# DeepFM on eight cores: the result laid along one partition by identity products, instead of down the partitions

## The chip, the cores and the metric

The kernel runs on the 8 cores of one Trainium2 chip, each core on an eighth of the batch. All cores run the same program and exchange nothing. The time is the device time in microseconds (us) of the slowest core. "Faster" and "slower" are meant against the median of the runs of the kernel before.

## The reference

A DeepFM recommender: 2048 samples, 26 sparse features with tables of 12500 rows of 64, and 13 dense features. In short:

```python
sparse_emb = emb_tables[feat, sparse_idx]                 # (2048, 26, 64)
emb = concatenate([(dense @ Wd)[:, None, :], sparse_emb], axis=1)
first = dense @ Wld + bld + lin_tables[feat, sparse_idx].sum(axis=1, keepdims=True)
sum_e = emb.sum(axis=1)
second = 0.5 * (sum_e * sum_e - (emb * emb).sum(axis=1)).sum(axis=1, keepdims=True)
h = relu(emb.reshape(2048, -1) @ W1)                      # 1728 -> 1024
h = relu(h @ W2)                                          # -> 512
h = relu(h @ W3)                                          # -> 256
y = bias + first + second + h @ Wout                      # (2048, 1)
```

All is float32. `bias + first + second` is called shallow below, `h @ Wout` deep.

## The kernel before

A core has 256 samples, in two tiles t = 0, 1 of 128 (`P`) samples, one to a partition. GpSimd gathers the embedding rows by indirect DMA, two features at a time: 13 chunks for each tile, 26 steps in all. PE transposes each chunk, ACT and DVE split it in a rounded part and a rest, and PE multiplies it with the split `W1`. Beside the chunks of tile 1, the kernel does layers 2 and 3 of tile 0. Behind the last chunk only tile 1 is left: relu and transposes of layer 1, layer 2 (`layer2_second`, line 564), `transpose2(1, 0)` and `transpose2(1, 1)` (line 575: the two halves of the second hidden layer), and `layer3(1, 0)`, `layer3(1, 1)` (line 587). Every engine works through its own program in order; semaphores join them. The order is written out by hand.

The end of tile t on DVE is `layer4(t)`: one instruction at line 418 takes the relu of layer 3 times `Wout` and sums along the row into `deep[:, t:t+1]`, a column of 128 partitions, and a 128x1 add at line 422 joins it to `shallow[:, t:t+1]`, which `fm_out(t)` (lines 403 to 409) has made earlier. The result `y` is 128 partitions by 2. SP waits for both columns and sends them in one DMA (line 209), in which each partition gives 8 bytes. Sample `2p + t` lies in tile t on partition p, so that those 8 bytes are next to each other in the output. Line 80 is the end of the program; SP comes to it behind the wait for `s_out`.

Names in the profile: `hidden` is `hidden1` or `hidden2`, `h_t` is `h1_t` or `h2_t`, `w_all` is `w3_all`, `late` and `acc` and `tp` are PSUM tensors (`acc` is `acc1`).

Of the kernel before, what the change touches and what calls it, by code (L numbers as in the profile page):

```python
# [5 lines left out]
F32 = mybir.dt.float32  # L6
# [3 lines left out]
ALU = mybir.AluOpType  # L10
# [3 lines left out]
P = 128  # L14
CORES = 8
BATCH, FEATURES, VOCAB, DIM, ND = 2048 // CORES, 26, 12500, 64, 13
H1, H2, H3 = 1024, 512, 256
TILES = BATCH // P
ROW = DIM + 1
AUG = ND + 2  # L20
# [55 lines left out]
FM_SUM, FM_Y = 2, 4  # L76


def deepfm(nc, table, idx, dense_t, dense_w, w1, w2, w3, out):
    with ExitStack() as ctx:  # L80
        def sb(name, shape, dt):
            return ctx.enter_context(nc.sbuf_tensor(name, shape, dt))

        def sem(name):
            return ctx.enter_context(nc.semaphore(name))
# [15 lines left out]
        ident = sb("ident", [P, P], F32)  # L101
# [19 lines left out]
        sum_sq = sb("sum_sq", [P, TILES], F32)  # L121
        shallow = sb("shallow", [P, TILES], F32)
        deep = sb("deep", [P, TILES], F32)
        y = sb("y", [P, TILES], F32)

        acc1 = ctx.enter_context(nc.psum_tensor("acc1", [P, TILES, HALVES, BANK], F32))
        late = ctx.enter_context(nc.psum_tensor("late", [P, 2, BANK], F32))
# [17 lines left out]
        s_t1, s_h1a, s_h1v = sem("h1_transposed"), sem("h1_copied_act"), sem("h1_copied_dve")  # L145
        s_l2, s_r2a, s_r2v = sem("l2_done"), sem("relu2_act"), sem("relu2_dve")
        s_t2, s_h2a, s_h2v = sem("h2_transposed"), sem("h2_copied_act"), sem("h2_copied_dve")
        s_shallow = sem("shallow_chain")
        s_l3, s_deep, s_y, s_out = sem("l3_done"), sem("deep_ready"), sem("y_ready"), sem("out_landed")

        def xt(s):
            at = s // 2 % (PLACES // 2) * P
            return tp[:, s % 2, at:at + P]

# [5 lines left out]
        def piece2_t(t, r):  # L162
            return acc1[:, 0, r, 0:PIECE] if t == 0 else tp[:, r, 0:PIECE]
# [7 lines left out]
        def acc3_of(t):  # L171
            return acc3[:, 0:H3] if t == 0 else acc1[:, 1, 0, 0:H3]
# [18 lines left out]
        @block.sync  # L191
        def _(sp):
            sp.dma_start(raw_idx[:, :, :], idx.rearrange("(p t) f -> p t f", t=TILES)).then_inc(s_idx, 16)
            for j, (u0, u1) in enumerate(W1_PARTS):
                if u1 > STAGES:
                    sp.wait_ge(s_whi, u1 - STAGES)
                    sp.wait_ge(s_wlo, u1 - STAGES)
                at = u0 % STAGES
                sp.dma_start(stage[:, at:at + u1 - u0, :],
                             w1[:, u0 * H1:u1 * H1].rearrange("p (u n) -> p u n", n=H1)).then_inc(s_w1[j], 16)  # L200
            for j in range(K2 // KPU):
                k0, k1 = KPU * j, KPU * (j + 1)
                sp.wait_ge(s_t, W2_BEHIND[j])
                sp.dma_start(w2_sb[:, k0:k1, :],
                             w2[:, k0 * H2:k1 * H2].rearrange("p (k n) -> p k n", n=H2)).then_inc(s_w2[j], 16)
            sp.wait_ge(s_t, W3_BEHIND)
            sp.dma_start(w3_all[:, :], w3).then_inc(s_w3, 16)
            sp.wait_ge(s_y, TILES)
            sp.dma_start(out.rearrange("(p t) o -> p (t o)", t=TILES), y[:, :]).then_inc(s_out, 16)
            sp.wait_ge(s_out, 16)  # L210

        @block.gpsimd
# [23 lines left out]
        def _(act):  # L236
# [16 lines left out]
            def x_step(s):  # L253
                act.wait_ge(s_t, s + 1)
                if s >= XRING:
                    act.wait_ge(*step_done(s - XRING))
                nc.scalar.activation(x_hi[:, s % XRING, :], xt(s), ACT.Copy).then_inc(s_xhi, 1)  # L257
# [71 lines left out]
        def _(dve):  # L329
# [16 lines left out]
            def x_step(s):  # L346
                dve.wait_ge(s_xhi, s + 1)
                rest(x_lo[:, s % XRING, :], xt(s),
                     x_hi[:, s % XRING, :].bitcast(F32)).then_inc(s_xlo, 1)
# [32 lines left out]
            def copy2(t):  # L382
                dve.wait_ge(s_t2, Q2 * t + 2)
                nc.vector.tensor_copy(h2_t[:, t, 2:4, :],
                                      piece2_t(t, 1).rearrange("p (k n) -> p k n", n=P)).then_inc(s_h2v, 1)
# [26 lines left out]
            def layer4(t):  # L412
                dve.wait_ge(s_l3, t + 1)
                if t == 0:
                    dve.wait_ge(s_w3, 16)
                else:
                    dve.wait_ge(s_deep, t)
                nc.vector.scalar_tensor_tensor(products[:, :], acc3_of(t), 0.0, wo[:, :], ALU.max, ALU.mult,
                                               accum_out=deep[:, t:t + 1]).then_inc(s_deep, 1)
                dve.wait_ge(s_deep, t + 1)  # L420
                dve.wait_ge(s_shallow, FM_Y * (t + 1))
                nc.vector.tensor_tensor(y[:, t:t + 1], deep[:, t:t + 1], shallow[:, t:t + 1],
                                        ALU.add).then_inc(s_y, 1)

            nc.vector.memset(part[:, 0:PARTS + 1:PARTS, 0:ROW], 0.0).then_inc(s_zero, 1)
            dve.wait_ge(s_feature, 1)
# [32 lines left out]
            relu2(1)  # L459
            copy2(1)  # L460
            layer4(1)

        @block.tensor
        def _(pe):
# [65 lines left out]
            def transpose1(t, q):  # L530
                if t == 0:
                    pe.wait_ge(s_r1a, Q1 // 2)
                    pe.wait_ge(s_r1v, Q1 // 2)
                elif q < Q1 // 2:
                    pe.wait_ge(s_r1a, Q1 // 2 * t + q + 1)
                else:
                    pe.wait_ge(s_r1v, Q1 // 2 * t + q - Q1 // 2 + 1)
                    pe.wait_ge(s_h2a, 1)
                    pe.wait_ge(s_h2v, 1)
                for k in range(2):  # L540
                    at = q * PIECE + k * P
                    last = nc.tensor.transpose(piece1_t(t, q)[:, k * P:(k + 1) * P], hidden1[:, at:at + P],  # L542
                                               ident[:, :])
                last.then_inc(s_t1, 1)
# [8 lines left out]
            def layer2_first(k):  # L553
                h1_ready(0, k)
                if k % KPU == 0:
                    pe.wait_ge(s_w2[k // KPU], 16)
                last = nc.tensor.matmul(acc2[:, :], h1_t[:, k, :], w2_sb[:, k, :], start=k == 0, stop=k == K2 - 1)  # L557
                if k == K2 - 1:
                    last.then_inc(s_l2, 1)

            def layer2_second(r):
                for k in range(K2):
                    h1_ready(1, k)
                    last = nc.tensor.matmul(acc2_half(1, r), h1_t[:, k, :],  # L564
                                            w2_sb[:, k, r * PIECE:(r + 1) * PIECE], start=k == 0, stop=k == K2 - 1)
                last.then_inc(s_l2, 1)

            def transpose2(t, r):
                if r == 0:
                    pe.wait_ge(s_r2a, t + 1)  # L570
                else:
                    pe.wait_ge(s_r2v, t + 1)
                for k in range(2):
                    at = r * PIECE + k * P
                    last = nc.tensor.transpose(piece2_t(t, r)[:, k * P:(k + 1) * P], hidden2[:, at:at + P],  # L575
                                               ident[:, :])
                last.then_inc(s_t2, 1)

            def layer3(t, r):
                if r == 0:  # L580
                    pe.wait_ge(s_h2a, t + 1)
                else:
                    pe.wait_ge(s_h2v, t + 1)
                if t == 0 and r == 0:
                    pe.wait_ge(s_w3, 16)
                for k in (2 * r, 2 * r + 1):
                    last = nc.tensor.matmul(acc3_of(t), h2_t[:, t, k, :], w3_sb[:, k, :], start=k == 0,  # L587
                                            stop=k == K3 - 1)
                if r == Q2 - 1:
                    last.then_inc(s_l3, 1)  # L590

            def beside(s):
                if s == S_HIDDEN1:
                    for q in range(Q1):
                        transpose1(0, q)
                if S_LAYER2 <= s < S_LAYER2 + K2:
                    layer2_first(s - S_LAYER2)
                if s == S_RELU2:
                    for r in range(Q2):
                        transpose2(0, r)  # L600
                if s == S_LAYER3:
                    for r in range(Q2):
                        layer3(0, r)
# [18 lines left out]
            layer2_second(0)  # L622
            layer2_second(1)
            transpose2(1, 0)
            transpose2(1, 1)
            layer3(1, 0)
            layer3(1, 1)


# [44 lines left out]
```

## Time and profile before

| | |
|---|---|
| median of 3 runs | 108.36 us (107.37 to 108.39) |
| the profiled execution | 107.95 us |
| its span, slowest core (core 1) | 106.2 us |
| spans of the eight cores | 100.2 to 106.2 us |
| busy share of core 1: PE, POOL, ACT, DVE | 67%, 61%, 42%, 39% |
| DMA queue q1 (SP's): packets | 1872 |

The profile follows one execution. The span runs from the first to the last instruction of a core; 107.95 - 106.2 = 1.75 us of the execution's time lies around it. Busy shares are means over the whole span and say little here, as the change touches the last few microseconds. That end of the program is read in the timeline and in the chain of waits.

### The profile page before, as it was taken

The numbers are of one execution on the slowest core, as the hardware profiler recorded it, in microseconds if no ns is written. First come the engines' busy times: TensorE is split into PE (matmuls) and PEld (weight loads), VectorE is DVE, ScalarE is ACT, GpSimd is POOL, SyncE is SP. The second block draws the span as 40 slices with busy tenths as digits, with TensorE's granted clock in tenths as the row PEclk, the third lists the DMA queues.
The fourth block names the chain that finished last, engine by engine and source line by source line (L and its number), as shares of the span: only waits on it lengthen the run. The fifth ranks groups of instructions, "written<-read, shape, count | busy, mean of one in ns | idle before, by whom it ended". The sixth has DMA issues, their size and how long they took to land.

```text
span 106.2 us, 1014 instructions; the slowest of 8 cores (100.2 to 106.2 us)
## 1 busy us (share of the span) xinstructions
PE 71.4 (67%) x284; PEld 50.4 (47%) x284; DVE 41.5 (39%) x84; ACT 44.2 (42%) x92; POOL 64.9 (61%) x83
## 2 busy tenths in 40 slices
PE   0007059944666668629599999588754899999830
PEld 0005037722434456416377666444441788788710
DVE  0101657776465553518238440012210363660320
ACT  3102999967888582825139711013010242411100
POOL 3479888888888888887588888888893000000000
PEclk9999999999999999985999999999999999999998
DMA  1899977999696629822777329421322000000000
GB/s 21 115 219 351 314 271 14 386 136 343 230 230 229 198 19 121 320 35 27 15 238 201 21 16 215 87 25 18 25 24 29 4 0 0 0 0 0 0 0 0
DMA packets 3601, 11.94 MB, mean 112 GB/s; under 512 B 1326, under 2 KB 1356, under 8 KB 2572
## 3 DMA queue, kind: packets, MB, share of 16 engines
q1 hardware_dynamic: 1872, 10.12, 28.0%
q0 software_dynamic: 1664, 1.73, 21.3%
q10 hardware_dynamic: 60, 0.02, 0.2%
q8 instruction: 2, 0.03, 0.1%
q14 instruction: 3, 0.02, 0.1%
HBM read 11.87 MB, written 0.00 MB: 112 GB/s over the span
## 4 chain that ended last, share of the span: by engine, by line
PE 35%; POOL 29%; DMA 18%; issue 12%; DVE 1%; ACT 0%; POOLq 0%; DVEq 0%
POOL emb L231 22%; DMA emb<-table,rows 16%; PE acc L497 16%; POOL fill L228 7%; PE late L564 7%; PE tp L493 4%; PE late L557 3%; DMA raw_idx<-idx 2%; PE acc L587 2%; PE late L587 2%; PE acc L542 1%; PE tp L542 0%; PE tp L575 0%; PE acc L575 0%; DVE hidden L380 0%
## 5 line engine op out<-in xcount | busy, mean ns | idle before, releaser
L231 POOL DMA_INDIRECT emb<-table,rows x52 | 49.4, 950 | 13.7 <-issue 9.9
L497 PE MATMUL acc<-w_hi,x_hi 128*128 128x512 f32 x52 | 20.1, 463 | 7.2 <-ACT x_hi L257 3.8
L257 ACT ACTIVATE x_hi<-tp 128x128 fp32r<-128x128 f32 x26 | 6.9, 274 | 36.7 <-PE tp L493 29.7
L340 DVE TENSOR_TENSOR x_lo<-tp,x_hi 128x128 fp32r<-128x128 f32 x26 | 7.5, 290 | 32.6 <-issue 18.3
L493 PE MATMUL tp<-ident,emb 128*128 128x128 f32 x26 | 8.3, 317 | 14.8 <-DMA emb<-table,rows 13.3
L497 PE MATMUL acc<-w_lo,x_hi 128*128 128x512 f32 x52 | 18.0, 423 | 0.0
L497 PE MATMUL acc<-w_hi,x_lo 128*128 128x512 f32 x52 | 17.5, 412 | 0.0
L228 POOL MEMSET fill<- 128x600 f32 x24 | 14.7, 614 | 1.5 <-PE tp L493 1.5
L264 ACT ACTIVATE w_hi<-stage 128x1024 fp32r<-128x1024 f32 x14 | 14.7, 1048 | 0.0
L493 PEld LDWEIGHTS tp<-ident,emb 128*128 128x128 f32 x26 | 3.9, 151 | 22.1 <-DMA emb<-table,rows 14.9
L497 PEld LDWEIGHTS acc<-w_hi,x_hi 128*128 128x128 f32 x52 | 8.8, 205 | 11.7 <-issue 5.7
L497 PEld LDWEIGHTS acc<-w_hi,x_lo 128*128 128x128 f32 x52 | 10.6, 203 | 2.6
L497 PEld LDWEIGHTS acc<-w_lo,x_hi 128*128 128x128 f32 x52 | 10.5, 204 | 2.5 <-issue 0.2
L340 DVE TENSOR_TENSOR w_lo<-stage,late 128x1024 fp32r<-128x1024 f32 x7 | 8.5, 1221 | 5.0 <-ACT late L263 2.5
L340 DVE TENSOR_TENSOR w_lo<-stage,acc 128x1024 fp32r<-128x1024 f32 x7 | 8.6, 1221 | 3.9 <-issue 2.5
L557 PE MATMUL late<-w_sb,h_t 128*128 128x512 f32 x16 | 8.2, 591 | 0.0
L359 DVE TENSOR_REDUCE part<-emb 128x130 f32<-128x520 f32 (+1 forms) x8 | 7.1, 887 | 0.3 <-issue 0.3
L263 ACT ACTIVATE late<-stage 128x1024 fp32r<-128x1024 f32 x7 | 7.2, 1022 | 0.0
L263 ACT ACTIVATE acc<-stage 128x1024 fp32r<-128x1024 f32 x7 | 7.2, 1022 | 0.0
L564 PE MATMUL late<-w_sb,h_t 128*128 128x256 f32 x32 | 7.1, 379 | 0.0
L467 PE MATMUL tp<-dense,dw 15*128 15x256 f32 x2 | 1.2, 710 | 7.9 <-DMA dense<-dense_t 7.9
L564 PEld LDWEIGHTS late<-w_sb,h_t 128*128 128x128 f32 x32 | 6.0, 190 | 0.8
(63 smaller groups left out, 49.4 us busy)
## 6 DMA issues: line engine op xcount, KB each, us to landing
stage<-w SPq DMA_DIRECT2D x6, 1024.0 KB
w_sb<-w SPq DMA_DIRECT2D x2, 1024.0 KB
stage<-w SPq DMA_DIRECT2D x2, 512.0 KB, 7.6
emb<-table,rows POOLq DMA_INDIRECT x52
w_all<-w SPq DMA_DIRECT2D x1, 640.0 KB
raw_idx<-idx SPq DMA_DIRECT2D x1, 26.0 KB, 2.4
dw<-dense_w ACTq DMA_DIRECT2D x1, 7.6 KB, 1.9
dense<-dense_t ACTq DMA_DIRECT2D x1, 15.0 KB, 6.4
```

The lines of the kernel that those rows point to most:

```text
L228: pool.memset(fill[:, :], 0.0).then_inc(s_fill, 1)
L231: pool.indirect_dma_start(out=emb[:, t, c, f * ROW:(f + 1) * ROW], out_offset=None, in_=table[:, :], in_offset=bass.IndirectOffsetOnAxis(a ...
L257: nc.scalar.activation(x_hi[:, s % XRING, :], xt(s), ACT.Copy).then_inc(s_xhi, 1)
L263: nc.scalar.activation(rounded(u).bitcast(F32R), stage[:, u % STAGES, :], ACT.Copy).then_inc(s_whp, 1)
L264: nc.scalar.activation(w1_hi[:, u, :], stage[:, u % STAGES, :], ACT.Copy).then_inc(s_whi, 1)
L340: return nc.vector.tensor_tensor(lo, whole, hi, ALU.subtract)
L359: nc.vector.tensor_reduce(part[:, 1 + b, :], emb[:, t, c0:c1, :].rearrange("p c d -> p d c"), AX.X, ALU.add).then_inc(s_sums, 1)
L493: nc.tensor.transpose(xt(s), emb[:, t, c, EMB], ident[:, :]).then_inc(s_t, 1)
L497: return nc.tensor.matmul(acc1[:, t, half, :], x[:, s % XRING, :], w[:, UNIT_OF[c], half * BANK:(half + 1) * BANK], start=start, stop=stop ...
L557: last = nc.tensor.matmul(acc2[:, :], h1_t[:, k, :], w2_sb[:, k, :], start=k == 0, stop=k == K2 - 1)
L564: last = nc.tensor.matmul(acc2_half(1, r), h1_t[:, k, :], w2_sb[:, k, r * PIECE:(r + 1) * PIECE], start=k == 0, stop=k == K2 - 1)
L587: last = nc.tensor.matmul(acc3_of(t), h2_t[:, t, k, :], w3_sb[:, k, :], start=k == 0, stop=k == K3 - 1)
```

## The change

The result is no longer kept down the partitions. `y` becomes one partition by 256, and its 256 numbers are made on PE: four products `y_row`, each with a 128x1 column (`shallow` or `deep` of a tile) as the stationary operand and the 128x128 identity as the moving one, so that the column comes out as a row of 128 on partition 0 of a PSUM bank. The product of `shallow` starts a sum and that of `deep` is added to it, in place of DVE's 128x1 add. DVE then copies the 1x256 row to SBUF (`rows_out`), and SP sends it in one DMA. Three of the four products stand between `transpose2(1, 0)` and `transpose2(1, 1)`; the fourth, of tile 1's `deep`, is behind layer 3. For the row to be in the order of the output, tile t now takes samples `128t + p`; the host lays out the dense inputs and the indices in that order, in arrays of the same shape.

```diff
-        y = sb("y", [P, TILES], F32)
+        y = sb("y", [1, BATCH], F32)
...
+        yrow = acc1[0:1, 1, 1, 0:BATCH]
...
-            sp.wait_ge(s_y, TILES)
-            sp.dma_start(out.rearrange("(p t) o -> p (t o)", t=TILES), y[:, :]).then_inc(s_out, 16)
+            sp.wait_ge(s_y, 1)
+            sp.dma_start(out.rearrange("b o -> o b"), y[:, :]).then_inc(s_out, 16)
             sp.wait_ge(s_out, 16)
...
                 nc.vector.scalar_tensor_tensor(products[:, :], acc3_of(t), 0.0, wo[:, :], ALU.max, ALU.mult,
                                                accum_out=deep[:, t:t + 1]).then_inc(s_deep, 1)
-                dve.wait_ge(s_deep, t + 1)
-                dve.wait_ge(s_shallow, FM_Y * (t + 1))
-                nc.vector.tensor_tensor(y[:, t:t + 1], deep[:, t:t + 1], shallow[:, t:t + 1],
-                                        ALU.add).then_inc(s_y, 1)
+            def rows_out():
+                dve.wait_ge(s_yrow, 1)
+                nc.vector.tensor_copy(y[:, :], yrow).then_inc(s_y, 1)
...
             layer4(1)
+            rows_out()
...
+            def y_row(t, part_of):
+                if part_of is shallow:
+                    pe.wait_ge(s_shallow, FM_Y * (t + 1))
+                else:
+                    pe.wait_ge(s_deep, t + 1)
+                last = nc.tensor.matmul(yrow[:, t * P:(t + 1) * P], part_of[:, t:t + 1], ident[:, :],
+                                        start=part_of is shallow, stop=part_of is deep)
+                if t == TILES - 1 and part_of is deep:
+                    last.then_inc(s_yrow, 1)
...
             transpose2(1, 0)
+            y_row(0, shallow)
+            y_row(0, deep)
+            y_row(1, shallow)
             transpose2(1, 1)
             layer3(1, 0)
             layer3(1, 1)
+            y_row(1, deep)
...
-    x = np.concatenate([a["r_dense"], ones], axis=1).reshape(CORES, P, TILES, AUG)
-    dense_t = x.transpose(0, 3, 2, 1).reshape(CORES, AUG, BATCH)
+    x = np.concatenate([a["r_dense"], ones], axis=1).reshape(CORES, TILES, P, AUG)
+    dense_t = x.transpose(0, 3, 1, 2).reshape(CORES, AUG, BATCH)
...
-    idx = a["r_sparse_idx"].reshape(CORES, BATCH, FEATURES)
+    idx = a["r_sparse_idx"].reshape(CORES, TILES, P, FEATURES).transpose(0, 2, 1, 3).reshape(CORES, BATCH, FEATURES)
```

PE's program from the transposes of layer 1 of tile 1 to its end, before (one row is one kind of instruction, with its output's shape and its count):

```order
128 L542 MATMUL tp<-ident,hidden 128x128 x4
129 L542 MATMUL acc<-ident,hidden 128x128 x4
130 L564 MATMUL late<-w_sb,h_t 128x256 x16
131 L575 MATMUL tp<-ident,hidden 128x128 x4
132 L587 MATMUL acc<-w_all,h_t 128x256 x4
133 L80 UNCONDITIONAL_BRANCH
```

The same stretch of the changed kernel (its lines 545, 567, 578 and 590 are 542, 564, 575 and 587 of before; 601 is `y_row`):

```order
128 L545 MATMUL tp<-ident,hidden 128x128 x4
129 L545 MATMUL acc<-ident,hidden 128x128 x4
130 L567 MATMUL late<-w_sb,h_t 128x256 x16
131 L578 MATMUL tp<-ident,hidden 128x128 x2
132 L601 MATMUL acc<-ident,shallow 1x128
133 L601 MATMUL acc<-ident,deep 1x128
134 L601 MATMUL acc<-ident,shallow 1x128
135 L578 MATMUL tp<-ident,hidden 128x128 x2
136 L590 MATMUL acc<-w_all,h_t 128x256 x4
137 L601 MATMUL acc<-ident,deep 1x128
138 L80 UNCONDITIONAL_BRANCH
```

Three products part the two pairs of transposes, and a fourth closes PE's program. Nothing else on PE moves.

DVE's last instructions before (from `fm_out(1)` on):

```order
67 L407 TENSOR_TENSOR sq<-sum_sq,sq 128x1
68 L409 SCALAR_TENSOR_TENSOR shallow<-sq,linear 128x1
69 L380 TENSOR_SCALAR hidden<-late 128x256
70 L384 COPY h_t<-tp 128x256
71 L418 SCALAR_TENSOR_TENSOR products,deep<-acc,w_all 128x256
72 L422 TENSOR_TENSOR y<-deep,shallow 128x1
73 L80 UNCONDITIONAL_BRANCH
```

And in the changed kernel:

```order
66 L410 TENSOR_TENSOR sq<-sum_sq,sq 128x1
67 L412 SCALAR_TENSOR_TENSOR shallow<-sq,linear 128x1
68 L383 TENSOR_SCALAR hidden<-late 128x256
69 L387 COPY h_t<-tp 128x256
70 L421 SCALAR_TENSOR_TENSOR products,deep<-acc,w_all 128x256
71 L425 COPY y<-acc 1x256
72 L80 UNCONDITIONAL_BRANCH
```

The 128x1 add at the end is replaced by a 1x256 copy out of PSUM, and tile 0's add, further up, is gone.

## Rows read from the trace of the kernel before

**Rows 1.** The list of cores: span and mean granted TensorE clock.

```profile
core 1: 106.2 us, clock 0.980
...
core 5: 100.2 us, clock 0.949
```

**Rows 2.** Chain of work that ended last, core 1: start us, us, what.

```profile
92.09 6.92 PE late L564 x32
...
99.95 1.75 PE acc L587 x8
...
102.19 0.16 DVE y L422
```

**Rows 3.** Timeline of core 1, its end: start us, us, engine, line, what.

```profile
98.62 0.35 PEld L575 LDWEIGHTS tp<-ident,hidden 128*128 128x128 f32 x2
98.83 0.38 PE L575 MATMUL tp<-ident,hidden 128*128 128x128 f32 x2
99.03 0.42 DVE L380 TENSOR_SCALAR hidden<-late 128x256 f32<-128x256 f32 x1 [3.97 <-PE late L564]
...
99.51 0.44 PE L575 MATMUL tp<-ident,hidden 128*128 128x128 f32 x2 [0.30 <-DVE hidden L380]
...
99.79 1.90 PE L587 MATMUL acc<-w_all,h_t 128*128 128x256 f32 x8
99.99 0.42 DVE L384 COPY h_t<-tp 128x256 f32<-128x256 f32 x1 [0.53 <-PE tp L575]
101.72 0.42 DVE L418 SCALAR_TENSOR_TENSOR products<-acc,w_all 128x256 f32<-128x256 f32 x1 [1.31 <-PE acc L587]
102.07 0.08 DVE L418 DVE_READ_ACCUMULATOR products<-acc,w_all 128x1 f32 x1
102.19 0.16 DVE L422 TENSOR_TENSOR y<-deep,shallow 128x1 f32<-128x1 f32 x1
102.37 0.35 SPq L209 DMA_DIRECT2D y_out<-y  x1
```

**Rows 4.** Waits of SP's queue, core 1: us in total, times, longest.

```profile
SPq L209 <- DVE y L422: 39.9, 1, 39.9
...
SPq L80 <- DMA y_out<-y: 3.0, 1, 3.0
```

**Rows 5.** DMA issues, core 1: KB, median us to landing.

```profile
raw_idx<-idx SPq DMA_DIRECT2D x1, 26.0 KB, 2.4
dw<-dense_w ACTq DMA_DIRECT2D x1, 7.6 KB, 1.9
...
y_out<-y SPq DMA_DIRECT2D x1, 1.0 KB, 3.4
```

**Rows 6.** DMA issues of core 0, then of core 3, then of core 5.

```profile
y_out<-y SPq DMA_DIRECT2D x1, 1.0 KB, 2.8
...
y_out<-y SPq DMA_DIRECT2D x1, 1.0 KB, 3.7
...
dw<-dense_w ACTq DMA_DIRECT2D x1, 7.6 KB, 1.7
```

**Rows 7.** Groups by form on PE and its weight loads: xcount, busy us, mean ns.

```profile
L587 PE MATMUL acc<-w_all,h_t 128*128 128x256 f32 x8 | 1.9, 380 | 0.0
...
L587 PEld LDWEIGHTS acc<-w_all,h_t 128*128 128x128 f32 x8 | 1.4, 189 | 0.2
L575 PEld LDWEIGHTS tp<-ident,hidden 128*128 128x128 f32 x4 | 0.5, 140 | 0.6 <-DVE hidden L380 0.5
```

**Rows 8.** Groups by form on DVE.

```profile
L432 DVE COPY part<-tp 128x130 f32<-128x130 f32 x1 | 0.3, 293 | 0.0
```

**Rows 9.** Timeline of core 1, when the other columns are ready.

```profile
88.93 0.08 DVE L418 DVE_READ_ACCUMULATOR products<-late,w_all 128x1 f32 x1
...
94.90 0.16 DVE L409 SCALAR_TENSOR_TENSOR shallow<-sq,linear 128x1 f32<-128x1 f32 x1
```

**Rows 10.** Windows of core 1: busy us by engine, PEclk, DMA share, GB/s.

```profile
98.00:100.00 2.00, 1.70 (x10) 1.30 (x9) 0.43 (x2) 0.39 (x1) 0.00 (x0) 1.00 0.00 0
```

More of the change, by code:

```diff
@@ L147, in deepfm @@
         s_t2, s_h2a, s_h2v = sem("h2_transposed"), sem("h2_copied_act"), sem("h2_copied_dve")
-        s_shallow = sem("shallow_chain")
+        s_shallow, s_yrow = sem("shallow_chain"), sem("y_transposed")
         s_l3, s_deep, s_y, s_out = sem("l3_done"), sem("deep_ready"), sem("y_ready"), sem("out_landed")
```

## The prediction

> **What bounds the kernel now.** I read four views, in this order. First the list of cores: the slowest is core 1 with 106.2 us, while core 5 needs 100.2 [rows 1]. The difference arises in the gathers at the front, not in the stretch that the change touches, so I work with core 1 and ask only what happens to its end. Second the chain of work that ended last [rows 2]: it goes through layer 2 of tile 1 (6.92 us from 92.09), then layer 3 (from 99.95), then the 128x1 add that makes `y` (102.19). From there on only the output DMA is left. Third the timeline of that end [rows 3], to see who waits for whom: PE does the first pair of transposes from 98.83, stands until DVE has the other half's relu (99.03 + 0.42 = 99.45), does the second pair from 99.51 and layer 3 from 99.79 to 101.69; DVE reduces from 101.72, reads the sum out at 102.07 to 102.15, adds from 102.19 to 102.35, and SP issues at 102.37. Fourth SP's queue [rows 4] and the DMA issues [rows 5, 6]: SP has waited 39.9 us for that add, so it is never late itself, and then waits 3.0 us for the landing; from issue to landing the output takes 3.4 us on core 1, 2.8 on core 0 and 3.7 on core 3 (the eight cores lie between these two). 102.37 + 3.4 = 105.8, and 0.4 us later the span ends at 106.2. So everything between the last layer and the end is one serial chain, and each term below counts in full.
>
> **The landing (removed: 128 pieces of 8 bytes; added: one row of 1024 bytes).** The trace holds no small write to HBM other than this one, so I bound the new landing from both sides. Below: `dw`, a load of 15 rows of 516 bytes, lands in 1.9 us on core 1 [rows 5]. `raw_idx`, with 128 rows of 208 bytes and thus as many pieces as the output, lands in 2.4 [rows 5]. So the number of pieces alone, for loads, is worth some 0.5 us; the output, of 1 KB only, takes another 1.0 us on top of `raw_idx`, and its spread over the cores (0.9 us, [rows 6]) is larger than I would expect of a fixed path. I read this as the price of many writers with 8 bytes each in one kilobyte. Above: nothing changes, 3.4. I take 2.0, near `dw`, as its row count is nearest to the new transfer's. Gain 3.4 - 2.0 = 1.4 us, with ends 0 and 3.4 - 1.7 = 1.7 (`dw` on core 5, the fastest landing of any transfer [rows 6]).
>
> Here [rows 5, 6] show that this write takes longer than loads with as many pieces and more bytes. The Trainium skill, "DMA: Bandwidth & Descriptors", section Specifications, has a transfer below 512 bytes done as read-modify-write; by that rule the 8-byte pieces pay and a 1024-byte one does not, which speaks for the gain. The same page, section "Anatomy of one DMA", puts some 2.0 us of a DMA down to a fixed part, mostly the receipt of the write, that scales with nothing (its fit is for GpSimd's path). If all 3.4 us here were of that kind the sum would end at +1.0 instead of -0.4 us; that is the second rival below.
>
> **The last product and the copy (added on the path).** Before, from the end of the read-out (102.15) to SP's issue (102.37) it is 0.22 us: the add and two handovers [rows 3]. Now DVE hands to PE: 99.45 to 99.51 shows 0.06 us for that. PE, idle by then, loads the column and does one float32 product of 128 columns, which is two instructions (layer 3's four products are eight in [rows 3], a transpose is one). The nearest row is the second pair of 128-column transposes, two instructions from a standstill, 0.44 us [rows 3]. The stationary column has one number per partition instead of 128, which I count as no dearer to load; against that, layer 3's 0.38 us for the last 256 columns is not twice the transposes' time for 128, so a float32 product may be somewhat longer or shorter than a transpose. I keep 0.44 and allow 0.30 to 0.65. Then PE hands to DVE in 0.04 us (99.95 to 99.99), DVE copies 256 numbers from PSUM, and SP issues 0.02 us later. The copy is on one partition, but its length along the row is that of `h_t`'s copy, 0.42 us [rows 3]; that length is what counts shows in the 130-long copy, 293 ns, against 0.16 us for one number [rows 3, 8]. Sum 0.06 + 0.44 + 0.04 + 0.42 + 0.02 = 0.98 us, against 0.22: +0.76 us, with ends 0.6 and 1.0.
>
> **The three products in the middle.** Their inputs are long there: tile 0's `deep` is read out at 88.93 + 0.08 = 89.01, tile 1's `shallow` is written at 94.90 + 0.16 = 95.06 [rows 9], and the products come at about 99.1. So their waits hold nobody, and the only question is PE's time. What is queued behind them on PE is the second pair of transposes, and behind that layer 3, that is, the whole rest of the path. The cover is the time in which PE waits for DVE's relu. Layer 3's eight instructions of 256 columns take 1.90 us, of which 0.38 is the length of the last one [rows 3, 7]: (1.90 - 0.38) / 7 = 0.217 us from one to the next. Half the columns, half of that: 0.108 us, and six instructions make 0.65 us. Layer 3 began 0.28 us behind the start of the second pair (99.51 to 99.79), so the products can begin about 0.28 behind the start of the first: 98.83 + 0.28 = 99.11, and they free PE at 99.76. The second pair started at 99.51 before, so it is 0.25 us late. Behind it nothing absorbs this: ACT's `h_t` and DVE's copy (99.99 to 100.41) are ready, by the same shift, before layer 3 asks for them. Term: +0.25 us. Lower end 0, if the six fit in the 0.40 us from 99.11 to 99.51. Upper end: if each instruction costs what a full weight load costs, 189 ns [rows 7], six make 1.13 us and the delay is 0.73 us.
>
> No row of this trace has a load of a single column; [rows 7] show 189 ns in layer 3 and 140 ns in the transposes for 128 columns. The Trainium skill, "TensorE: Matmul & The Clock Gate", section LDWEIGHTS, lets a load take its number of columns over 1.2 GHz, by which a load of one column is next to nothing; by that rule the middle term stays at 0.25, by the full loads it is 0.73.
>
> **The edits that cost nothing.** The clock at this end is granted in full (1.00, that is 2.4 GHz [rows 10]), and more PE work there will not lower it on that account. Tile 0's add on DVE (0.16 us) is gone at 89 us, where DVE goes on to a block sum that nobody on the chain waits for. The new order of samples changes which table rows are fetched together, but indices are random either way; count and shape of gathers, of `raw_idx` and of `dense` are the same, so the front of the kernel has no cause to move, up or down. SP's issue itself took 0.35 us and is part of the 3.4.
>
> **The sum.** -1.4 + 0.76 + 0.25 = -0.39 us for the profiled execution: 107.95 becomes 107.56, and its span 106.2 becomes 105.8. That execution lies 0.41 us below the median of the three runs, so against 108.36 the forecast is 107.97, say 108.0 us, a change of 0.4%. A measurement of this kernel tells about 1% (1.08 us) from no change, so this would read as the same.
>
> **The rivals.**
> (a) Both PE terms are at their low ends and the landing at its low end: -1.7 + 0.6 + 0 = -1.1 us, 107.3. For it: single-column loads may be short and the products may overlap the transposes' drain. Against it: all three bounds at once.
> (b) The landing is set by the write's way to HBM and back and not by the pieces. Then the serial PE and DVE detour is paid for nothing: +0.76 + 0.25 = +1.01 with an unchanged landing, 109.4; with a landing as fast as core 0's 2.8 us, +0.4, 108.8. It decides from a landing of 3.4 - 1.01 = 2.4 us on: above that the kernel is slower than before. For it: no row shows a write of fewer pieces, and the two loads differ by only 0.5 us. Against it: 3.4 for 1 KB beside 2.4 for 26 KB.
> (c) The small products are bound by something other than columns (weight loads, or a fixed price of each instruction): the middle costs 0.73 and the last product 0.2 more, -1.4 + 0.96 + 0.73 = +0.3 us, 108.7. For it: PE's transposes, also small, start only 0.14 us apart by their weight loads. Against it: those load 128 columns.
> (d) The row is not sent as one piece. The access it is given is one row of 256 numbers, contiguous on both sides; were it cut to single numbers, 256 pieces would stand against 128 before, and the 1.4 us that I blame on pieces would double rather than vanish: +1.01 + 1.4 = +2.4 us, 110.8. Were it cut into 16 pieces of 64 bytes, the forecast holds.
>
> **How the numbers follow.** Chances: forecast 0.50 (own range 107.4 to 108.5), (a) 0.15, (b) 0.15, (c) 0.15, (d) 0.05. The 8-in-10 range takes the forecast, (c), most of (a) and the greater part of (b): 107.0 to 109.3. Faster by over 1% means below 107.28: half of (a) and a little of the forecast's edge, 0.12 in all. Slower by over 1% means above 109.44: (d) and a third of (b), 0.10. The rest, 0.78, is within 1%.
>
> **What would show it.** In the changed kernel's DMA issues, `y_out` should land in about 2.0 us with a narrower spread over the cores (right if 1.8 to 2.3; (b) if above 2.4). The timeline should show six instructions at line 601 from about 99.1 on this clock, 0.65 us long, and the second pair of transposes should start 0.93 us after the first (98.83 to 99.51, 0.68, before; 1.41 by (c)). From the end of the read-out to SP's issue there should be 0.98 us instead of 0.22. I would be wrong above all through the landing, the one term with no row of its own kind, and through a shift in the gathers at the front, which can move the slowest core by more than all of this.

## The result, and the profile after

The changed kernel took 104.80 us (median of 4 runs, 104.24 to 105.47) against 108.04 us of the kernel before (4 runs, 107.37 to 108.39): 3.1% faster, ratio 0.969 with an interval of 0.960 to 0.978. The forecast was 108.0 us, no change that can be measured, with a range of 107.0 to 109.3. Here and below the ratios are of undisturbed runs alone, which were few in places (2 of the changed kernel's 6 in experiment 5, 4 of the 22 of the kernel before in 7 and 9), and the medians are of all runs, so the two can differ by over 1%.

The slowest core is again core 1: 102.4 us against 106.2 [rows 1], 3.8 us less. The chain that ended last (start us, us, what) says how much of that lies in the stretch that the change touches:

```profile
89.52 6.91 PE late L567 x32
...
96.65 0.75 PE acc L601 x6
...
100.02 0.39 PE acc L601 x2
...
100.44 0.41 DVE y L425
```

Layer 2 of tile 1 starts at 89.52 us instead of 92.09 [rows 2]. 2.57 us of the 3.8 thus lie ahead of the stretch that the change was meant to touch, and 1.23 us in it. The timeline of core 1's end (start us, us, engine, line) answers to [rows 3]:

```profile
96.27 0.38 PE L578 MATMUL tp<-ident,hidden 128*128 128x128 f32 x2
96.47 0.42 DVE L383 TENSOR_SCALAR hidden<-late 128x256 f32<-128x256 f32 x1 [3.96 <-PE late L567]
96.58 0.09 PEld L601 LDWEIGHTS acc<-ident,shallow 128*1 128x1 f32 x2 [0.17 <-issue]
96.58 0.38 PE L601 MATMUL acc<-ident,shallow 128*1 128x128 f32 x2
...
96.80 0.38 PE L601 MATMUL acc<-ident,deep 128*1 128x128 f32 x2
...
97.01 0.38 PE L601 MATMUL acc<-ident,shallow 128*1 128x128 f32 x2
97.32 0.20 PEld L578 LDWEIGHTS tp<-ident,hidden 128*128 128x128 f32 x2 [0.22 <-issue]
97.33 0.44 PE L578 MATMUL tp<-ident,hidden 128*128 128x128 f32 x2
...
99.88 0.08 DVE L421 DVE_READ_ACCUMULATOR products<-acc,w_all 128x1 f32 x1
100.02 0.09 PEld L601 LDWEIGHTS acc<-ident,deep 128*1 128x1 f32 x2 [0.93 <-DVE products L421]
100.02 0.38 PE L601 MATMUL acc<-ident,deep 128*1 128x128 f32 x2 [0.53 <-DVE products L421]
100.44 0.41 DVE L425 COPY y<-acc 1x256 f32<-1x256 f32 x1 [0.47 <-PE acc L601]
100.88 0.32 SPq L212 DMA_DIRECT2D y_out<-y  x1
```

And the waits of SP's queue, with the packets of its DMA queue (answers to [rows 4] and [rows 5]):

```profile
SPq L80 <- DMA y_out<-y: 0.9, 1, 0.9
```

```profile
q1 hardware_dynamic: 1730, 10.12, 31.5%
```

Three things are to be read here. The two pairs of transposes start 1.06 us apart (96.27 to 97.33) instead of 0.68: the middle costs 0.38 us. From the read-out's end (99.96) to SP's issue (100.88) it is 0.92 us instead of 0.22: the last product and the copy cost 0.70. From SP's issue to the end of the span it is 102.4 - 100.88 = 1.5 us instead of 106.2 - 102.37 = 3.8: the landing gives back 2.3 us, of which SP's wait has 2.1 (3.0 to 0.9). -2.3 + 0.70 + 0.38 = -1.2 us. The queue's packets fell from 1872 to 1730, by 142: if the old output was 128 pieces and 16 marks of completion (144) and the new one a single piece and a single mark, that is exactly the difference, so the row did go out as one piece through one queue.

Two questions were open: whether the 2.57 us ahead of the change are its doing (the order of samples in the gathers), and what made the old landing so long.

### The profile page after: what moved, and what is told of

Same layout as the page of the kernel before. It is cut to its first block, busy times and chain, and to the rows that moved or that the text cites. A ratio compares the mean times of both kernels' runs of the same rounds, so it can differ in the third digit from the quotient of the medians.

```text
span 102.4 us, 1027 instructions; the slowest of 8 cores (99.0 to 102.4 us)
## 1 busy us (share of the span) xinstructions
PE 75.3 (74%) x292; PEld 53.3 (52%) x292; DVE 41.5 (41%) x83; ACT 44.3 (43%) x92; POOL 64.9 (63%) x83
## 3 DMA queue, kind: packets, MB, share of 16 engines
q1 hardware_dynamic: 1730, 10.12, 31.5%
## 4 chain that ended last, share of the span: by engine, by line
PE 55%; DMA 18%; POOL 13%; ACT 5%; issue 5%; another core or an unknown queue 1%; DVE 1%; ACTq 1%; POOLq 0%
PE acc L500 27%; DMA emb<-table,rows 13%; POOL emb L234 9%; PE late L560 8%; PE late L567 7%; DMA dense<-dense_t 5%; PE tp L496 4%; POOL fill L231 4%; ACT w_hi L267 2%; PE acc L590 2%; PE late L590 2%; PE tp L470 1%; PE acc L601 1%; ACT acc L266 1%
## 5 line engine op out<-in xcount | busy, mean ns | idle before, releaser
L500 PE MATMUL acc<-w_hi,x_hi 128*128 128x512 f32 x52 | 21.6, 495 | 3.9 <-ACT x_hi L260 2.7
L500 PE MATMUL acc<-w_lo,x_hi 128*128 128x512 f32 x52 | 18.6, 437 | 0.0
L500 PE MATMUL acc<-w_hi,x_lo 128*128 128x512 f32 x52 | 18.3, 431 | 0.4 <-DVE x_lo L343 0.4
L500 PEld LDWEIGHTS acc<-w_hi,x_hi 128*128 128x128 f32 x52 | 9.6, 225 | 9.3 <-ACT x_hi L260 4.6
L500 PEld LDWEIGHTS acc<-w_lo,x_hi 128*128 128x128 f32 x52 | 11.1, 217 | 2.6
L560 PE MATMUL late<-w_sb,h_t 128*128 128x512 f32 x16 | 9.0, 649 | 0.0
```

The costliest lines, as they stand in the source:

```text
L500: return nc.tensor.matmul(acc1[:, t, half, :], x[:, s % XRING, :], w[:, UNIT_OF[c], half * BANK:(half + 1) * BANK], start=start, stop=stop ...
```

## The experiments

For each kernel I give the median and, since cores 1 and 3 vary by several microseconds in any kernel (in 50 executions of the kernel before, core 1 from 101.8 to 110.1 us, core 0 from 100.6 to 104.2), a second number: the **quiet cores**, that is for each of the cores 0, 2, 4, 5, 6 and 7 its shortest span over the runs, and the mean of these six. For the kernel before it came out as 100.42, 100.43 and 100.27 us on three chips. The shortest of many runs lies lower than the shortest of few, and the kernel before has 17 runs beside 4 to 10 of the others in experiments 1 to 4. With each core's median in place of its shortest span, the differences to the kernel before are -0.95 us in experiment 1, -1.92 in 3, +1.09 in 4 and -0.73 in 5, so the ones below hold to some 0.2 us. The third is the time from SP's last issue to the end of the span, mean of the eight cores of the profiled run; for the kernel before it is 3.64 us (3.18 to 4.10), for the changed one 1.55 (1.52 to 1.59).

**1. The row, with the old order of samples.** The changed kernel with

```diff
-                nc.vector.tensor_copy(y[:, :], yrow).then_inc(s_y, 1)
+                nc.vector.tensor_copy(y[:, :].rearrange("o (p t) -> o t p", t=TILES),
+                                      yrow.rearrange("o (t p) -> o t p", p=P)).then_inc(s_y, 1)
```

and the host's old layout of `x` and `idx`.

> The row of products and the single 1 KB output, but the samples in the order of before (sample 2p + t in tile t); DVE's last copy puts the 256 numbers in place with a stride. The traces give the tail -2.2 (landing 3.4 to 1.2) + 0.7 (last product and copy) + 0.3 (three products in the middle) = -1.2 us; the whole kernel moved -3.2 us. Theory TAIL (all of the gain is in the output's end, the part beyond 1.2 us included): 104.8 us, as the changed kernel. Theory ORDER (the new order of samples makes the gathers of the slowest cores cheaper by some 2 us, the tail brings 1.2): 106.8 us. Theory SPREAD (the slowest core's front differs between executions, the order means nothing): 106.8 us too, and the changed kernel would not hold its 104.8.

106.15 us (6 runs) against 106.57 (17 runs) of the kernel before beside it, ratio 0.989 (0.978 to 1.001). The total does not tell the theories apart. Quiet cores 99.68 us, 0.74 less than before, landing 1.56.

**2. The order of samples alone.** The kernel before with the three changed lines on the host, and nothing else; its results come out in another order than the reference's.

> The kernel before with only the host's order of samples changed (sample 128t + p in tile t); the output is written as before, so it is in another order than the reference's. Theory ORDER: 106.0 us, 2 us faster than before, with the spans of cores 1 and 3 down to some 104. Theory TAIL and theory SPREAD: 108.0 us, same as before.

106.86 us (8 runs) against 106.57. Quiet cores 100.47 us, as before; cores 1 and 3 on the mean 104.4 and 104.5 us against 104.6 and 104.3. Theory ORDER falls: the gathers don't mind which samples go together.

**3. The landing alone.** `line` is one partition with 256 zeros; `y` is computed but not sent.

```diff
-            sp.wait_ge(s_y, TILES)
-            sp.dma_start(out.rearrange("(p t) o -> p (t o)", t=TILES), y[:, :]).then_inc(s_out, 16)
+            sp.wait_ge(s_y, TILES + 1)
+            sp.dma_start(out.rearrange("b o -> o b"), line[:, :]).then_inc(s_out, 16)
```

> The kernel before, with its last DMA replaced: SP waits for the same add, but then sends 256 zeros from one partition as one row of 1024 bytes (the results y are not sent). No products, no copy, old order of samples. This prices the landing alone. By the trace of the changed kernel (0.32 us of issue and 0.9 of waiting against 3.4) it should be 2.2 us faster than before, 105.8 us. Theory TAIL, with a gain beyond what the trace shows: 103.9 us. If the landing were no cheaper than I predicted, 2.0 us, it would be 106.6.

103.74 us (4 runs) against 106.57, ratio 0.978 (0.967 to 0.989). Quiet cores 98.55 us, 1.87 less than before; landing 1.54 us. By the ratio that is 2.3 us, beside the 2.2 expected. The row is worth 1.9 us on a quiet core, whose old landing was 3.5 us on the mean, and more on cores 1 and 3, where three traces with the old output show 3.8 to 4.1.

**4. The detour alone.** The changed kernel's products and copy, with the old order, but SP sends `down`, a 128x2 tile of zeros:

```diff
-            sp.dma_start(out.rearrange("b o -> o b"), y[:, :]).then_inc(s_out, 16)
+            sp.dma_start(out.rearrange("(p t) o -> p (t o)", t=TILES), down[:, :]).then_inc(s_out, 16)
```

> The products and the copy of the changed kernel, old order of samples, but SP then sends a separate 128x2 tile of zeros as 128 pieces of 8 bytes as before (the results are not sent). This prices the detour alone: all theories +1.0 us, 109.0 us (0.7 for the last product and copy, 0.3 for the three in the middle). If instead it is no slower than before, the detour is not on the path that sets the time.

108.54 us (10 runs) against 106.57, ratio 1.007 (0.998 to 1.017), so the total alone doesn't settle it. The quiet cores do: 101.55 us, +1.13, beside +1.08 that the timelines give. Landing 3.66 us, as before. On the quiet cores the parts add up: -1.87 + 1.13 = -0.74, and kernel 1, which has both, shows -0.74; by medians it is -1.92 + 1.09 = -0.83 beside -0.95, so that they meet to the hundredth is luck.

**5. The changed kernel again.**

> The changed kernel once more, beside the kernel before on one chip. In the first four kernels the six cores other than 1 and 3 repeat well: the mean of each one's fastest span is 100.42 us for before, 98.55 with the row DMA alone, 101.55 with the detour alone and 99.68 with both, while cores 1 and 3 vary by some 2 us at their front. Theory SPREAD (the change is worth -1.9 of landing and +1.1 of detour, and the rest of the 3.2 us measured first was the fronts of cores 1 and 3): 0.75 us faster than before, so some 105.8 against 106.6, ratio 0.993. Theory ORDER or TAIL: the 3% of the first measurement come again, 103.4 us.

106.05 us (6 runs) against 106.94 (11 runs), ratio 0.978 (0.969 to 0.988). Quiet cores 99.75 us, 0.68 less than before, as theory SPREAD has it. The ratio fits neither theory well: 0.993 lies outside its interval, and the 3% did not come again. The traces show how far the fronts move by themselves. In kernels whose front is that of the kernel before (before, 2, 3 and three of 6), the timelines of cores 1 and 3 have `layer2_second` of tile 1 begin between 87.7 and 91.9 us, and in the two traces of the changed kernel between 89.2 and 90.9; on core 2 it is 86.8 to 87.5 in every kernel. All executions of the study together: kernel before 106.97 us (55 runs, the first four included, 104.65 to 111.92), changed kernel 105.30 (its 4 and these 6, 103.95 to 106.75). That is 1.7 us or 1.6%, about half of what the first measurement showed. The chips have different shares in the two medians.

**6. What makes the old landing long.** Three kernels like kernel 3 (zeros sent, no products), but from 16 partitions, in pieces of 64, 8 and 16 bytes; and a fourth in which only the last 32 numbers go out at the end, as 16 pieces of 8 bytes. Each was profiled in one execution:

```diff
-            sp.dma_start(out.rearrange("b o -> o b"), line[:, :]).then_inc(s_out, 16)
+            sp.dma_start(out.rearrange("(k n j) o -> n k (j o)", n=16, j=2),
+                         line[:, :].rearrange("n (k j) -> n k j", j=2)).then_inc(s_out, 16)
```

(this is the one with 8 bytes; j=4 gives 16 bytes, and 64 bytes are `"(n k) o -> n (k o)"` with n=16.)

> As the row DMA alone (old order, old add, zeros sent instead of y), but from 16 partitions with 64 bytes each. Theory PIECES (the 3.4 us come of many pieces of 8 bytes): one piece for each of 16 queues, SP waits about 0.9 us as with the single row. Theory QUEUES (the landing grows with how many DMA queues write into one kilobyte, whatever the size): SP waits some 2.5 to 3.3 us, as with 128 pieces.

> As the last one, from 16 partitions, but each partition's 64 bytes go out as 8 pieces of 8 bytes, interleaved with the other partitions' in the output. Theory PIECES: as before, SP waits 2.5 to 3.3 us. Theory PARTITIONS (what costs is the reading from 128 partitions): about 1 us.

> As the version with 128 pieces of 8 bytes from 16 partitions, but 64 pieces of 16 bytes, four to a queue. If the price goes by the number of pieces in a queue (1 piece 1.0 us of waiting, 8 pieces 2.2 to 2.8): some 0.2 us for each further piece, 1.6 us. If a piece below some size is dear whatever their number: 2.2 us or more.

> What makes 128 pieces of 8 bytes dear, their size or their number? The row of 1024 zeros is cut in two: 224 numbers go out at the start of the kernel (14 partitions, 64 bytes each), and only the last 32 at the end, from 16 partitions with 8 bytes each: 16 pieces of 8 bytes, one to a queue. From SP's issue to the end of the span: 1.71 us with 16 pieces of 64 bytes, 1.77 with 64 of 16, 3.2 with 128 of 8. Theory SIZE (a write of 8 bytes is dear by itself): 3 us or more. Theory NUMBER (eight of them behind each other in a queue, or 128 writers in one kilobyte, are dear): 1.7 to 2.0 us.

| output at the end | packets of q1 | issue to end of span, mean of 8 cores |
|---|---|---|
| 1 piece of 1024 bytes, one partition (3) | 1730 | 1.54 us |
| 16 of 64, 16 partitions | 1760 | 1.71 |
| 16 of 8, 16 partitions | 1788, with the part sent early | 1.72 |
| 64 of 16, 16 partitions | 1808 | 1.77 |
| 128 of 8, 16 partitions | 1872 | 3.22 |
| 128 of 8, 128 partitions (before) | 1872 | 3.64 |

SP's waits of the slowest core show the same, first for 64 pieces of 16 bytes, then for 128 of 8 from 16 partitions:

```profile
SPq L80 <- DMA y_out<-line: 1.0, 1, 1.0
```

```profile
SPq L80 <- DMA y_out<-line: 2.5, 1, 2.5
```

Neither the partitions read from (16 are nearly as slow as 128; theory PARTITIONS) nor the size of a piece by itself (16 pieces of 8 bytes are as fast as 16 of 64) nor the number of queues (by the packets, 16 marks of completion in every row but the first; theory QUEUES) makes the difference. Theory SIZE falls. Theory NUMBER holds in so far as eight pieces in a queue are slow and one is fast, but it is no even price for each piece: four of 16 bytes are as fast as one, where 1.6 us of waiting or at least 2.2 had been expected and 1.0 was measured. Whether 64 pieces of 8 bytes would be fast was not tried, so number and size can't be told apart between the last two steps.

**7. The products behind layer 3.** The changed kernel with only the three products moved:

```diff
             transpose2(1, 0)
-            y_row(0, shallow)
-            y_row(0, deep)
-            y_row(1, shallow)
             transpose2(1, 1)
             layer3(1, 0)
             layer3(1, 1)
+            y_row(0, shallow)
+            y_row(0, deep)
+            y_row(1, shallow)
             y_row(1, deep)
```

> The changed kernel with only the three products moved behind layer 3. If the pause there (0.53 us until DVE's product is read out) takes them: -0.38 us against the changed kernel, the quiet cores' fastest spans 99.3 us on the mean, of which the split copy of the last version then has -0.12. If they push the last product back: 99.4 to 99.6 us.

105.03 us (12 runs) against 107.00 (22 runs), ratio 0.996 (0.987 to 1.005), unclear. Quiet cores 99.28 us, 0.4 less than the changed kernel on the mean. The transposes are 0.68 us apart again, and from read-out to issue it is 0.97 us instead of 0.92 (core 1): the pause takes the products but for some 0.05 us.

**8. The same with the row's halves apart.** Tile 0's half in the bank of `acc3`, copied by ACT; DVE copies 128 numbers:

```diff
+        yrow = [late[0:1, 1, PIECE:PIECE + P], acc1[0:1, 1, 1, 0:P]]
...
-                nc.vector.tensor_copy(y[:, :], yrow).then_inc(s_y, 1)
+                nc.vector.tensor_copy(y[:, P:], yrow[1]).then_inc(s_y, 1)
...
+            act.wait_ge(s_yrow, 1)
+            nc.scalar.activation(y[:, 0:P], yrow[0], ACT.Copy).then_inc(s_y, 1)
```

> The changed kernel with the three products moved behind layer 3, where PE waits for DVE's product anyway (0.53 us idle), and with tile 0's half of the row in another PSUM bank and copied by ACT, so that DVE's last copy has 128 numbers instead of 256. The traces of the changed kernel give -0.38 us for the middle (1.06 to 0.68 us between the pairs of transposes) and -0.12 for the copy (0.41 to 0.29), if six instructions of 0.108 us fit in the pause: -0.5 us against the changed kernel, 1.25 us faster than before, 105.3 us. A rival: the products don't fit in the pause and push the last one back by 0.1 to 0.3 us, then -0.2 to -0.4.

105.46 us (6 runs) against 106.94 (11 runs), ratio 0.989 (0.982 to 0.996); quiet cores 99.15 us. Its timeline on core 1, from the read-out on:

```profile
100.84 0.08 DVE L423 DVE_READ_ACCUMULATOR products<-acc,w_all 128x1 f32 x1
...
101.03 0.38 PE L603 MATMUL acc<-ident,deep 128*1 128x128 f32 x2
101.45 0.28 DVE L427 COPY y<-acc 1x128 f32<-1x128 f32 x1 [0.53 <-PE acc L603]
101.76 0.32 SPq L212 DMA_DIRECT2D y_out<-y  x1
```

The copy is 0.28 us and read-out to issue 0.84. With the middle back at 0.68 us this is 0.46 us less on the path than in the changed kernel; the quiet cores show 0.5 to 0.6. The totals don't show it: the changed kernel beside it on the same chip had 106.05 us and a ratio of 0.978, no worse than this one's 0.989.

**9. No products at all: four pieces of 128 bytes.**

```diff
-                nc.vector.tensor_tensor(y[:, t:t + 1], deep[:, t:t + 1], shallow[:, t:t + 1],
+                nc.vector.tensor_tensor(y[:, t, 0:1], deep[:, t:t + 1], shallow[:, t:t + 1],
                                         ALU.add).then_inc(s_y, 1)
+                dve.wait_ge(s_y, t + 2)
+                nc.vector.transpose(y_t[:, t, :], y[:, t, :]).then_inc(s_yt, 1)
...
+            for t in range(TILES):
+                sp.wait_ge(s_yt, t + 1)
+                sp.dma_start(out[t * P:(t + 1) * P, :].rearrange("(b j) o -> b (j o)", j=32),
+                             y_t[0:P:32, t, :]).then_inc(s_out[t], 16)
```

> The order of samples of the change, but no products on PE: DVE adds deep and shallow as before, into column 0 of a 128x32 tile of zeros, and one DVE transpose of its four 32x32 blocks lays 32 results along each of the partitions 0, 32, 64 and 96. Each tile is sent by itself, in 4 pieces of 128 bytes; tile 0's goes out long before the end. Theory PIECES: SP waits about 0.9 us at the end as with one row, and the detour is one DVE instruction, 0.2 to 0.3 us with its handover, instead of 1.1: the mean of the quiet cores' fastest spans 98.55 + 0.25 = 98.8 us (before 100.4, changed kernel 99.7), the whole 1.6 us faster than before, 105.2 against 106.8. Theory ONE ROW (only a single piece is cheap): SP waits 2 us or more and it is no faster than the changed kernel.

105.49 us (9 runs) against 107.00 (22 runs), ratio 0.992 (0.984 to 1.000). Quiet cores 99.22 us, 0.4 more than expected. The timeline of core 3, the slowest:

```profile
99.33 0.08 DVE L423 DVE_READ_ACCUMULATOR products<-acc,w_all 128x1 f32 x1
99.44 0.16 DVE L429 TENSOR_TENSOR y<-deep,shallow 128x1 f32<-128x1 f32 x1
99.64 0.21 DVE L432 STREAM_TRANSPOSE y_t<-y 128x32 f32<-128x32 f32 x1
99.88 0.51 SPq L212 DMA_DIRECT2D y_out<-y_t  x1
```

The detour is what it should be, 0.47 us from read-out to issue (0.25 more than the add alone). But the issue takes 0.51 us instead of 0.32, and from issue to the end it is 1.99 us, not 1.54. Theory ONE ROW falls as well, but 0.45 of the gain goes there; why this DMA, with a partition step of 32, is slower to issue was not followed up. SP's wait for this landing is 1.0 us.

## Why the prediction was wrong

**The order of the times**, that is the chain behind layer 2, was read rightly: every term counted in full, and on the quiet cores the parts tried alone add up to the whole.

**The landing, -1.4 us, is the term that failed.** It measured -2.3 us on core 1 (3.8 to 1.5 from issue to end; as issue and landing alone, the prediction's own terms, 3.4 to 1.2) and -1.9 on the quiet cores, outside my own lower bound of -1.7. The reading behind it, that many 8-byte pieces in one kilobyte are the price, stood (kernels 3 and 6; whether size or number, between 64 pieces of 16 bytes and 128 of 8, is open), but I took `dw`'s 1.9 us [rows 5] for what any small DMA needs. A load of 15 rows at the start of the kernel is no floor for one row written at its end: that takes 0.32 us to issue and 0.9 to wait. The trace held no row nearer to it, and a bound from a row of another kind should have been left open below. Of the two rules of the Trainium skill, "DMA: Bandwidth & Descriptors", sections Specifications and "Anatomy of one DMA", that were weighed there, the one on transfers under 512 bytes pointed the right way, but 16 pieces of 64 and of 8 bytes land 0.2 us behind one of 1024 (the kernels of 6), so the runs don't show such a price as a matter of size alone; the fixed 2.0 us of the other, which the page fits for GpSimd's path, is more than the whole of this landing took from issue on (1.2 us).

**The last product and copy, +0.76 us:** +0.70. The load of a single column and the product together took 0.38 us, not 0.44.

**The middle, +0.25 us:** +0.38. The six instructions came at 0.108 us each as worked out (96.58, 96.80, 97.01: 0.21 to 0.22 for two). What I left out are the seams: the first product's load stands 0.17 us behind the transposes' loads, and the second pair's load 0.22 us behind the products', both put down to issue, though DVE's relu was there since 96.89. The products began 0.03 us later than forecast, and the second pair 0.10 us after the 0.65 us of the products were over. The groups of single-column loads and of their products (busy us, mean ns) are these:

```profile
L601 PEld LDWEIGHTS acc<-ident,shallow 128*1 128x1 f32 x4 | 0.3, 82 | 0.2 <-issue 0.2
```

```profile
L601 PE MATMUL acc<-ident,shallow 128*1 128x128 f32 x4 | 0.8, 272 | 0.0
```

82 ns for a load of one column stand against 140 and 189 for one of 128 [rows 7]. That is the direction of the rule cited from the Trainium skill, "TensorE: Matmul & The Clock Gate", though far from in proportion to the columns; rival (c), with loads as dear as full ones, falls.

**The level, 108.36 us, was taken as steady to 1%, and this is what carried the time out of the range.** The chain gives -1.2 us on core 1, so with the right terms the forecast would have been 107.1, still far above 104.8. The other 2 us of the measured difference lie ahead of that stretch. Kernel 2 shows that the order of samples is not their cause: it moves neither the total nor the quiet cores. That the rest of the change isn't either is argued, not shown: on core 2 `layer2_second` of tile 1 starts at 86.9 and 87.3 us in the changed kernel's traces and at 86.9 to 87.2 in those with the front of before, and on cores 1 and 3 it moves by 4 us among the latter (experiment 5), but the second pair of kernels side by side still differed by 2.2% in its ratio (0.9 us by medians). The time is that of the later one of cores 1 and 3 in 49 of 50 executions of the kernel before, and those two vary at their front from run to run. Three runs within 1% of each other, all above the 106.92 us that is the median of 51 later ones, had looked like a steady level. The prediction names a shift at the front as one of its two ways to be wrong, "by more than all of this", and still gave only 0.12 to a gain of over 1%. With the 51 runs of before at 106.92, -1.2 us makes 105.7; the changed kernel's ten give 105.3.

**The rivals.** (a), -1.1 us by low ends everywhere, stands beside the -1.2 measured on the path, but by luck: its landing was too small (-1.7 against -2.3), its PE and DVE terms too (+0.6 against +1.08), and the errors cancel. (b) falls by kernel 3, (d) by the packets (1730) and kernel 3. What makes the fronts of cores 1 and 3 vary stays open. On the chip of the last kernel of 6 it was cores 5 and 7 that came last, in one run of the kernel before (103.8, 103.6) as in that of the kernel beside it (102.1, 102.6), so it seems to go with the chip or the placing and not with the data of these samples.

## What to carry to other kernels

A small output at the end of a kernel is serial time: count from the last issue to the end of the span, and ask into how many pieces it falls. Here 128 pieces of 8 bytes cost 1.9 to 2.3 us more than one row, and from the same 16 partitions 1.45 us more than 64 pieces of 16 bytes, which leaves room for a detour of about 1 us on the engines; a transpose on DVE, or products put where PE waits anyway, make that detour cheaper on the quiet cores (by 0.4 to 0.6 us). And before a forecast leans on a median, look at which core sets it and how far that core moves from run to run: a change whose terms add up to 1.2 us, or 1.1%, was measured here as 3.1% and as 2.2%, while the quiet cores gave between 0.7 and 0.95 us each time, by shortest spans or by medians.

## What the runs showed of the hardware that I had not expected

- One row of 1024 bytes written to HBM from one partition was complete 0.8 to 0.9 us after an issue of 0.32 us, on all eight cores of five kernels. A load of 15 rows had 1.5 to 2.3 us from issue to landing in the same traces.
- Sixteen pieces of 8 bytes end 1.72 us after issue, 64 of 16 bytes 1.77, and 128 of 8 bytes 3.2 to 3.7 (means of eight cores): a step between the last two, with nothing measured in between.
- A float32 product with a single stationary column and 128 moving ones follows the last at 0.21 to 0.22 us, as two instructions, and its weight loads take 82 ns each.
- A DMA of 4 pieces from partitions 0, 32, 64 and 96 took 0.51 us to issue, one from 1, 16 or 128 neighbouring partitions 0.32 to 0.36.
